# Attention scores of two heads as two adjacent 64-row tiles of the array, in block-major order

## The edit

A pair of score products, one for each head, is issued together in steps 0, 2 and 4. The queries of both heads are kept once; each product reads the 64 partitions of its head. The groups are counted block by block (tile 0 of both heads, tile 1 of both, tile 2 of both) instead of head by head. The pair waits for all maskings before it. VectorE copies the queries in one instruction instead of two, and GpSimd no longer writes zeros into them.

```diff
@@ TensorE
-            def scores(w, g):
-                h, qt = g // TB, g % TB
+            def scores(w, qt):
+
                 pe.wait_ge(s("qkT_ready"), w.u + 1)
-                pe.wait_ge(s("masked"), w.u * 6 + g + 1)
-                pe.matmul(bank[4 + g % 2][0:P, 0:(qt + 1) * P], qT[:, w.par, h, qt * P:(qt + 1) * P],
-                          kT[:, w.par, 0:(qt + 1) * P], start=True, stop=True).then_inc(s("scored"), 1)
+                pe.wait_ge(s("masked"), w.u * 6 + 2 * qt + 2)
+                for h in range(2):
+                    half = slice(h * HD, (h + 1) * HD)
+                    pe.matmul(bank[4 + h][0:P, 0:(qt + 1) * P], qT[half, w.par, qt * P:(qt + 1) * P],
+                              kT[half, w.par, 0:(qt + 1) * P], start=True, stop=True).then_inc(s("scored"), 1)
...
             def turn_probs(w, g):
-                h, qt = g // TB, g % TB
+                qt, h = g // 2, g % 2
...
             def weigh(w, g):
-                h, qt = g // TB, g % TB
+                qt, h = g // 2, g % 2
+                at = h * TB + qt
...
                 for g in range(6):
                     if l1:
                         turn_probs(l1, g)
-                    if w:
-                        scores(w, g)
+                    if w and g % 2 == 0:
+                        scores(w, g // 2)
@@ ScalarE
             def exps(w, g):
-                h, qt = g // TB, g % TB
+                qt, h = g // 2, g % 2
...
             def copy_probs(w, g):
-                wd = (g % TB + 1) * P
+                wd = (g // 2 + 1) * P
@@ GpSimd
-            pool.memset(qT[:, :, :, :], 0.0).then_inc(s("q_zero"), 1)
@@ VectorE
             def take_qkT(w):
                 v.wait_ge(s("qk_turned"), w.u + 1)
-                v.tensor_copy(qT[0:64, w.par, 0, :], bank[2][0:64, 0:N])
-                v.tensor_copy(qT[64:128, w.par, 1, :], bank[2][64:128, 0:N])
+                v.tensor_copy(qT[:, w.par, :], bank[2][:, 0:N])
                 v.tensor_copy(kT[:, w.par, :], bank[3][:, 0:N]).then_inc(s("qkT_ready"), 1)
 
             def mask_scores(w, g):
-                wd = (g % TB + 1) * P
+                wd = (g // 2 + 1) * P
```

More of the change, by code:

```diff
@@ L207, in build @@
         vv = a.take(P, HP, TB, 2, HD + 1)
-        qT = a.take(128, 2, 2, N)
+        qT = a.take(128, 2, N)
         kT = a.take(128, 2, N)
@@ L621, in weigh @@
                 for j in range(qt + 1):
-                    m = pe.matmul(bank[7][0:P, g * (HD + 1):(g + 1) * (HD + 1)], ptT[:, g % 2, j * P:(j + 1) * P],
+                    m = pe.matmul(bank[7][0:P, at * (HD + 1):(at + 1) * (HD + 1)], ptT[:, g % 2, j * P:(j + 1) * P],
                                   vv[:, bass.ds(w.hp, 1), j, h, :].rearrange("p o d -> p (o d)"),
@@ L1293, in _ @@
             v.wait_ge(s("load_attn"), 80)
-            v.wait_ge(s("q_zero"), 2)
+            v.wait_ge(s("q_zero"), 1)
             def take_projection(w, t):
```

## What the kernel has to compute

```python
q = _rope(q, sin, cos)
k = _rope(k, sin, cos)
scale = 1.0 / np.sqrt(KD)
att = jnp.einsum('bhqd,bhkd->bhqk', q, k) * jnp.asarray(scale, x.dtype)
mask = jnp.tril(jnp.ones((t, t), dtype=bool))
att = jnp.where(mask[None, None], att, jnp.asarray(-jnp.inf, x.dtype))
att = jax.nn.softmax(att, axis=-1)
y = jnp.einsum('bhqk,bhkd->bhqd', att, v)
y = y.transpose(0, 2, 1, 3).reshape(b, t, H * VD)
return y @ W_out.T + b_out
```

## The kernel as it stood

| | |
|---|---|
| time, median of three | 2920.88 us |
| span of the profiled execution | 2925.8 us |
| TensorE matmul busy | 2214.4 us (76%) |
| TensorE weight load busy | 1729.8 us (59%) |
| VectorE busy | 1178.0 us (40%) |
| ScalarE busy | 688.3 us (24%) |
| GpSimd busy | 637.5 us (22%) |
| matmul instructions of the scores (line 604) | 768, 228.4 us busy |

### Its profile

One profiled execution on the slowest core, in us unless ns is written; L12 is line 12 of the kernel. 1 busy time (PEld: TensorE's weight loads), 2 busy tenths in 40 slices (PEclk: granted clock), 3 DMA queues, 4 the chain that ended last, 5 costly groups with the idle time before them and its releaser, 6 DMA issues.

```text
span 2925.8 us, 38476 instructions
## 1 busy us (share of the span) xinstructions
PE 2214.4 (76%) x10689; PEld 1729.8 (59%) x10690; DVE 1178.0 (40%) x3544; ACT 688.3 (24%) x1707; POOL 637.5 (22%) x849
## 2 busy tenths in 40 slices
PE   7000798999999998430788256789999999999970
PEld 6000576777777776420566134546668888888860
DVE  4000575777777776710344247841111111111112
ACT  1000233334334433100233134311111212112110
POOL 0000221222222221176444234316000101010100
PEclk9555899999999999575899677889999999999995
DMA  4745551000000000042344211113014444444413
GB/s 155 73 58 59 59 60 26 1 0 0 0 0 0 0 1 11 18 151 75 109 126 120 79 57 51 63 43 88 0 54 180 170 179 168 171 173 164 172 63 118
DMA packets 112896, 226.60 MB, mean 77 GB/s; under 512 B 22133, under 2 KB 92801, under 8 KB 104371
## 3 DMA queue, kind: packets, MB, share of 16 engines
q1 hardware_dynamic: 86176, 188.60, 24.0%
q0 software_dynamic: 26640, 37.13, 4.1%
HBM read 185.51 MB, written 66.49 MB: 86 GB/s over the span
## 4 chain that ended last, share of the span: by engine, by line
PE 39%; POOL 5%; DMA 5%; DVE 3%; issue 3%; SPq 2%; POOLq 1%; ACT 1%; PEldq 0%; PEld 0%; DVEq 0%; ACTq 0%
PE bank L889 15%; PE bank L899 7%; PE bank L681 5%; DMA arena<-expert_results 4%; PE bank L772 4%; POOL expert_rows L1149 3%; PE bank L694 3%; PE bank L787 1%; POOLq L306 1%; SPq L519 1%; ACT arena L1028 1%; PE bank L764 1%; SPq L460 1%; POOL arena L1181 1%; PE bank L554 1%
## 5 line engine op out<-in xcount | busy, mean ns | idle before, releaser
L585 PE MATMUL bank<-arena 128*125 128x384 f32 (+1 forms) x768 | 289.6, 501 | 238.3 <-POOL arena L1110 235.1
L889 PE MATMUL bank<-arena 128*128 128x256 f32 x1984 | 435.2, 380 | 0.8 <-issue 0.8
L889 PEld LDWEIGHTS bank<-arena 128*128 128x128 f32 x1984 | 375.7, 191 | 51.3 <-issue 1.2
L1653 DVE TENSOR_TENSOR arena<-bank,arena 128x256 f32<-128x256 f32 x248 | 105.4, 425 | 550.8 <-ACT arena L1061 550.8
L585 PEld LDWEIGHTS bank<-arena 128*125 128x125 f32 x768 | 132.0, 191 | 293.6 <-issue 241.7
L959 ACT ACTIVATE arena<-bank 125x125 f32<-125x125 f32 (+2 forms) x384 | 145.4, 379 | 478.8 <-PE bank L613 478.3
L622 PEld LDWEIGHTS bank<-arena 125*125 125x125 f32 x1536 | 223.4, 189 | 51.5 <-DVE normed L1334 8.5
L604 PE MATMUL bank<-arena 128*125 128x125 f32 (+2 forms) x768 | 228.4, 379 | 2.0 <-DVE arena L1318 1.6
L1116 POOL TENSOR_TENSOR arena<-arena 125x128 f32<-125x128 f32 x192 | 89.0, 463 | 630.3 <-DVE arena L1310 630.3
L899 PE MATMUL bank<-arena 128*128 128x256 f32 x992 | 219.2, 379 | 1.0 <-issue 1.0
L622 PE MATMUL bank<-arena 125*125 125x65 f32 (+1 forms) x1536 | 212.5, 261 | 6.5 <-DVE normed L1334 6.5
(11 more groups left out here) (156 smaller groups left out, 3173.2 us busy)
## 6 DMA issues: line engine op xcount, KB each, us to landing
arena<-ffn_w_dram SPq DMA_DIRECT2D x31, 2048.0 KB, 7.8
arena<-ffn_w_dram SPq DMA_DIRECT2D x31, 1024.0 KB, 4.9
expert_rows<-empty_row_dram SPq DMA_DIRECT2D x1, 14006.5 KB, 252.8
arena<-expert_rows SPq DMA_DIRECT2D x109, 128.5 KB, 2.1
arena<-expert_results SPq DMA_DIRECT2D x32, 375.0 KB
expert_rows<-empty_row_dram SPq DMA_DIRECT2D x1, 7967.0 KB, 386.3
arena<-expert_rows SPq DMA_DIRECT2D x31, 257.0 KB, 3.2
arena<-ffn_w_dram SPq DMA_DIRECT2D x1, 6144.0 KB, 23.5
```

The costliest lines, as they stand in the source:

```text
L585: m = pe.matmul(bank[(w.par + t) % 2][0:P, 0:UW], xtb[:, c, t * P:(t + 1) * P], win[:, c, bass.ds(w.hp * UW, UW)], start=(c == 0), stop=(c ...
L889: m = pe.matmul(bank[f % 2][:, q * SR:(q + 1) * SR], w(i, c, f), xsT[:, i, c, :], start=(c == 0), stop=(c == DC - 1))
```

## A guess before measuring

TensorE was taken to bound the attention part; closed rounds sum to 14.9 us a unit, 14.3 with half the overlap, 1.55 over 12.75, times 64 is 99 us: 3020 us, range 2960 to 3085.

## Timing with the edit

Run time went up by 2.2%.

The changed kernel takes 2986.38 us (median of 4, 2982.59 to 2991.02), the kernel before beside it 2921.87 us (median of 4). The ratio is 1.0222, 95% interval 1.0204 to 1.0239: 64.5 us slower. Beside the first four experiments the kernel before took 2897.89 us and beside the last two, on another chip, 2895.3 us. So kernels are compared by their ratios to the kernel before that was measured beside them, and a ratio is turned to microseconds with 2896 us.

A forecast was written before the change was run, and what follows sets the result against it.

The forecast's parts named there:

- The array bounds the attention part: Attention part before the change: TensorE is the bound, busy 197.39 of 200 us, VectorE 153.04; 12.75 us a unit.
- The loop of projection, masking, pair, projection closes: Each round of a unit: the pair waits for the masking behind the projection; rounds of 4.65, 5.4 and 4.85 us.
- Half of the overlap is won: Score pairs: perfect overlap gives back 1.25 us a unit, 80 us in all; about half of that expected.
- Times 64: Whole attention part: 1.55 us more a unit over 12.75, times 64 units, is 99 us.
- No gain from VectorE's saved copy: Query copy taken off VectorE: saves nothing, as VectorE has slack.
- the strongest way to the other side: VectorE gets ahead, the loop stays open: overlap gives back 40 to 80 us, about 2860 us; chance of faster 0.12.

The follow-up runs named there:

- the first four experiments: Changed kernel with full-row pairs, 1.0367; with both groups masked first, 0.9989; with both edits, 1.0028; kernel before with the longer wait alone, 1.0176.
- the last two: Changed kernel, both groups masked first, both products on the first head's 64 partitions, 1.0230; changed kernel measured again, 1.0247 of the kernel before.

## Looking back

### Why the prediction was right, and where its terms were off

Main cause. The changed kernel is 64.5 us slower because the pair of score products waits for the masking just before it, and VectorE does that masking behind the taking of a projection that TensorE has just made. TensorE made a projection, stood idle (on average 0.83 us ahead of the pair two blocks wide and 0.33 us ahead of the pair three blocks wide), made the pair, and only then the next projection. Two runs show it from both sides. With both groups of a pair masked ahead of the projection, and all else of the change kept, the ratio to the kernel before went from 1.0222 (1.0247 when it was measured again) to 0.9989. And in the kernel before, that longer wait alone made it 1.0176 times as long.

**The array bounds the attention part: right for the kernel before.** It was busy 197.39 of 200 us before. In the changed kernel it was busy 180.48, and the loop bounds the part instead.

**The loop of projection, masking, pair, projection closes: right in two rounds of three, and the third agreed by luck.** Forecast were rounds of 4.65, 5.4 and 4.85 us with full products and no overlap. The changed kernel has 4.40, 4.80 and 4.89 us from projection to projection, in sum 14.1 us a unit; the forecast was 14.3 with half of the overlap. The kernel before has 3.78, 3.72 and 5.17. Its second round, from projection to projection:

```profile
598.29 1.51 PE L585 MATMUL bank<-arena 128*125 x4
...
602.01 1.51 PE L585 MATMUL bank<-arena 128*125 x4
```

The changed kernel's second and third rounds, with their pairs; the second began with the projection at 616.67:

```profile
620.15 0.90 PE L606 MATMUL bank<-arena 64*125 64x375 f32 x4 [0.39 <-DVE arena L1326]
...
621.47 1.51 PE L585 MATMUL bank<-arena 128*125 x4
...
625.94 0.48 PE L606 MATMUL bank<-arena 64*125 64x125 f32 x4
626.36 1.55 PE L585 MATMUL bank<-arena 128*125 128x384 f32 x4
```

The second round came out 0.6 us shorter: the widest pair took 0.83 us and not 1.25, and the way from the projection to the pair 3.48 and not 3.75. The third round was forecast as closed by a masking behind an addition. It isn't: its pair, one block wide, doesn't wait, and TensorE has work of its own for all of the 4.89 us.

**Half of the overlap is won: about right in sum, wrong in its parts.** The forecast put 0.6 us a unit back, because each product is two instructions on the same rows. In truth nearly all overlaps: with both products on the same 64 partitions the kernel was 2.41%, 70 us, longer than with two tiles, of 80 us possible. What is lost is paid for the change of rows: those same non-overlapping 64-row products were 2.02%, 58 us, longer than full 128-row products. The Trainium skill, on the page "TensorEngine Tiling (Array Packing)", section Key Properties, says that changing the tiling mode, unlike changing the tile, drains TensorE; the trace agrees, with 0.39 us for each visit of a pair. So in a full TensorE the tiles net 11 us. Behind a wait they net 35 to 42 us: with the changed kernel's wait but products over all 128 rows, the ratio to the kernel before was 1.0367. There TensorE is empty when the pair begins, so entering costs nothing more; this last reading is an inference from the two differences.

**Times 64: the term that missed.** 1.55 us a unit gave 99 us, and the difference of the steady part, 14.1 less 12.75, would give 86; measured were 64.5. The failed step is the extrapolation of a full stretch to the whole attention part. From the first projection to the last the kernel before took 821.4 us (304.5 to 1125.9) and the changed one 886.8 (297.8 to 1184.6), 65.4 us more. (The two profiled executions differ by 54.8 us in all: the changed kernel's first projection came 6.7 us sooner, and what follows the last took 3.9 us less.) The windows of the first 13 units or so and of the other 50, before and then after (from and to, length, busy time and instructions of TensorE, its weight load, VectorE, ScalarE and GpSimd, then the granted clock and the DMA's share and rate):

```profile
304.50:483.30 178.80, 157.12 (x827) 120.61 (x827) 117.04 (x381) 56.44 (x142) 40.91 (x91) 0.91 0.46 55
483.30:1125.90 642.60, 636.08 (x3780) 506.88 (x3780) 489.48 (x1611) 255.50 (x655) 152.33 (x339) 1.00 0.00 0
```

```profile
297.80:475.70 177.90, 151.89 (x824) 106.55 (x825) 107.90 (x368) 56.73 (x142) 40.93 (x91) 0.96 0.40 56
475.70:1184.60 708.90, 643.37 (x3782) 470.11 (x3782) 452.61 (x1562) 256.57 (x654) 152.06 (x338) 1.00 0.00 0
```

The 50 units pay 66.3 us, 1.3 us each, where the forecast had 64 units pay 1.55. The first stretch pays nothing: its pairs wait 17.4 us for maskings, but the kernel before has other gaps there, 19.4 us of waits put down to issue where the changed one has 7.2, and its mean granted clock is lower, 0.91 against 0.96. How much of this is chance is open. In other executions the same stretch took 165.9 and 167.7 us with both groups masked first, and 170.4 to 175.7 with the wait, so the wait may cost up to 10 us there. Why there were fewer of the other gaps was not tried.

**No gain from VectorE's saved copy, and the strongest way to the other side: the first fits, the second was not met.** VectorE had slack before (153.04 of 200 us busy), and no run took the copy alone. The loop closed as the order of the code has it. Even with the loop open the gain was 0.1%, not the 40 to 80 us given for that case: the change of rows leaves 11 us of the tiles' gain, and pairs in block-major order with full rows cost 8 us by themselves (ratio 1.0028).

### What to carry to other kernels

When two operations are issued as a pair, both of their buffers must be free at once: look at what the second one's consumer does between its input being ready and its release, and move that consumer ahead of anything that waits for the same engine. A wait is priced by the round it closes, from one start of the looping instruction to the next, with both engines' work in it, not by the busy shares: here both engines had idle time afterwards, TensorE 19.5 us and VectorE 72.5 us of 200. Tiling a product in a kernel whose other products use all rows should be counted as overlap won less a fixed price for each visit; here, in a full TensorE, the pair one block wide lost 0.17 us against full rows, the pair two blocks wide won 0.03 and the pair three blocks wide 0.24.

### What the runs showed of the hardware

- Two float32 products on partitions 0 to 63 and 64 to 127 run at once although each is two instructions: the pair of 375 columns took 0.83 us to the next instruction, against 1.26 us with full rows and 1.46 us on the same 64 partitions. The Trainium skill, "TensorE: Matmul & The Clock Gate", Part 3, says that several small matmuls, each on a tile of its own, run concurrently in the array; the trace agrees. The four weight loads of the pair overlap as well, 0.30 us for all of them against 0.92 us on the same partitions:

```profile
606.68 0.30 PEld L606 LDWEIGHTS bank<-arena 64*125 64x125 f32 x4
```

```profile
600.02 0.92 PEld L606 LDWEIGHTS bank<-arena 64*125 64x125 f32 x4
```

- A visit to 64-row products in a stretch of full-row ones costs 0.39 us, read from pairs of 64-row products on the same partitions against pairs of full rows: 0.09 on entering, 0.20 until the next instruction starts, and 0.10 until the one after. With two tiles the 0.09 and the 0.10 stand in the trace as well. In the first of the two rows above, the first weight load starts with the pair's first matmul, at 606.68; with full rows it starts 0.11 us ahead of the matmul at 609.78:

```profile
609.67 0.72 PEld L605 LDWEIGHTS bank<-arena 128*125 128x125 f32 x4
```
